# Attention and ternary feed-forward layer: four places for the sums of weights, other turns, scalings behind sums of banks, blocks written out

### What is the reference?

```python
x = L0_attn_x                                        # (4, 1024, 256) float32
z = layernorm(x)
q, k, v = (split_heads(binlin(z, W, b)) for W, b in ((Wq, bq), (Wk, bk), (Wv, bv)))   # 16 heads of 16
att = softmax(einsum('bhtd,bhsd->bhts', q, k) * 16 ** -0.5)
y = binlin(merge_heads(einsum('bhts,bhsd->bhtd', att, v)), Wp, bp)
x = x + layernorm(y)
z = layernorm(x)
h = silu(tlin(z, w1_w, w1_s)) * tlin(z, w2_w, w2_s)  # 256 -> 1024
h = gelu(tlin(h, h1_w, h1_s))                        # 1024 -> 1024
h = gelu(tlin(h, h2_w, h2_s))                        # 1024 -> 1024
x = x + layernorm(tlin(h, w3_w, w3_s))               # 1024 -> 256
```

### What was edited?

The sums get four places instead of two (two more in `v_aug`, whose scratch for the check moves to `low_bits`), with a semaphore for each pair; they are made at other turns. The load of the tail's y goes from turn 1 to 11, that of its x to turn 26. In the feed-forward part ScalarE normalises Z after `high(i, 13)`, VectorE scales and biases Z and adds x later, and all engines but TensorE's inexact branch have their 8 blocks written out.

```diff
@@
-SUM_TURNS = (2, 3, 4, 5, 6, 7, 10, 11, 12, 13, 14, 18, 19, 20, 21, 22, 23, 25, 27, 29, 31, 37, 41, 42, 45, 47, 48, 52, 54,
-             56, 58, 59)
+SUM_TURNS = (2, 3, 4, 5, 10, 11, 12, 13, 18, 19, 20, 21, 25, 27, 29, 31, 37, 38, 41, 42, 45, 47, 48, 52, 54, 55, 56, 57, 58,
+             59, 60, 61)
@@
+        def sum_at(j):
+
+            if j % 4 < 2:
+                return qk[j % 4][:, :]
+            return v_aug[:, :, :, :, :].rearrange("p q t j n -> p (q t j n)")[:, (j % 4 - 2) * HM:(j % 4 - 1) * HM]
@@
-                sp.dma_start(dst, qk[j % 2][:, :]).then_inc(sum_stored[j % 2], 16)
+                sp.dma_start(dst, sum_at(j)).then_inc(sum_stored[j // 2 % 2], 16)
@@
-                if t == 1:
+                if t == 11:
                     for i in range(2):
                         sp.wait_ge(part_stored[i], 16 * 2 * (QK // 2) * PROJECTED)
                     load_tail_y(sp, y_scr, tail_in, 0, 0)
+                if t == 26:
                     sp.dma_start(tail_in.x1[:, :, :], x_blk[0]).then_inc(tail_in.x_loaded[0], 16)
@@
-                if t == 62:
+                if t == 63:
                     turn_bits()
@@
-                dst, prior = qk[j % 2][:, :], qk[1 - j % 2][:, :]
-                if j >= 2:
-                    dve.wait_ge(sum_stored[j % 2], 16 * (j // 2))
+                dst, prior = sum_at(j), sum_at(j - 1)
+                if j >= 4:
+                    dve.wait_ge(sum_stored[j // 2 % 2], 32 * (j // 4))
@@
-                bits = v_aug[:, :, :, :, :].rearrange("p q t j n -> p (q t j n)")[:, 0:HM].bitcast(I32)
+                dve.wait_ge(low_bits_done, 4 * (QUADS - len(AT_W) + sum(c < SUM_TURNS[j] for c in AT_CHECK)))
+                bits = low_bits[:, 0:HM]
@@
-                if t == 60:
+                if t == 62:
                     dve.wait_ge(low_bits_done, 4 * QUADS)
                     dve.wait_ge(sum_checked, 2 * SUM_UNITS)
                     dve.tensor_reduce(row_bits[:, :], w_bits[:, :], AX.X, ALU.max).then_inc(bits_done, 1)
-                if t == 62:
+                if t == 63:
                     dve.wait_ge(bits_turned, 1)
@@
+                        if b + 1 == BATCH:
+                            dve.wait_ge(sum_checked, 2 * sum(s <= t for s in SUM_TURNS))
                         check_w(2 * i)
@@
-        def blocks(step, fori):
+        def blocks(step):
+
+            for i in range(BLOCKS):
+                step(i, i % 2, divmod(i + 1, BATCH_BLOCKS) if i + 1 < BLOCKS else None)
+
+        def blocks_in_loop(step, fori):
 
             step(0, 0, (0, 1))
             with fori(0, BATCH - 1) as b:
@@ (GpSimd; SyncE, ScalarE and VectorE likewise)
-            blocks(step, pool.Fori)
+            blocks(step)
@@ (TensorE)
                 form = F32R
-                blocks(step, pe.Fori)
+                blocks(step)
             with pe.Else():
                 form = F32
-                blocks(step, pe.Fori)
+                blocks_in_loop(step, pe.Fori)
@@ (ScalarE)
                 copy_z(i, 1, 1)
-                if ahead:
-                    normalise(Z, i + 1, zn, zn, z_norm)
                 high(i, 12)
                 copy_u2(i, 1, 0)
                 copy_u2(i, 1, 1)
                 high(i, 13)
+                if ahead:
+                    normalise(Z, i + 1, zn, zn, z_norm)
                 gelu(i, 1, Q22, 0)
@@ (VectorE)
-                if ahead:
-                    scale_z(i)
                 low(i, 6)
                 add_c22(i, 0, 0)
                 add_c22(i, 0, 1)
                 if ahead:
-                    bias_z(i)
+                    scale_z(i)
                 low(i, 7)
                 if ahead:
+                    bias_z(i)
                     dve.wait_ge(z_done, i + 1)
                     stats_of(Z, zn, range(TILES))
@@
                 low(i, 12)
-                if ahead:
-                    add_x(i, 1 - u, ahead[0])
                 low(i, 13)
                 add_c22(i, 1, 0)
                 add_c22(i, 1, 1)
                 if ahead:
+                    add_x(i, 1 - u, ahead[0])
                     dve.wait_ge(x1_done, i + 1)
                     stats_of(X1, x1[1 - u], range(TILES))
```

More of the change, by code:

```diff
@@ L1047, in _ @@
             store_y(HALVES - 1)
-            for slot in range(2):
-                sp.wait_ge(sum_stored[slot], 16 * SUM_UNITS // 2)
+            for pair in range(2):
+                sp.wait_ge(sum_stored[pair], 16 * SUM_UNITS // 2)
         @block.gpsimd
@@ L1749, in step @@
                     stream(i, n)
-            blocks(step, sp.Fori)
+            blocks(step)
             for a in range(TILES):
@@ L2082, in step @@
                     high_of_x1(i)
-            blocks(step, act.Fori)
+            blocks(step)
             for a in range(TILES):
@@ L2314, in step @@
                     scale_out(i)
-            blocks(step, dve.Fori)
+            blocks(step)
             last_out(BLOCKS - 1, (BLOCKS - 1) % 2)
```

### What did one profiled run look like?

How to read it: one execution, slowest core, us unless ns; L and a number is a source line. 1 busy time by engine, 2 the same in 40 slices (tenths; PEclk the granted TensorE clock), 3 DMA queues, 4 the chain that set the end, 5 groups by cost and what they waited for, 6 DMA issues and landing times.

```text
span 1237.7 us, 22032 instructions
## 1 busy us (share of the span) xinstructions
PE 1146.8 (93%) x8241; PEld 777.0 (63%) x8241; DVE 753.5 (61%) x1165; ACT 918.5 (74%) x1218; POOL 80.9 (7%) x140
## 2 busy tenths in 40 slices
PE   6799999999999938798999999999999999999997
PEld 4233333333333202223999999989999989999997
DVE  7355434543455134894776777768767677686666
ACT  6789999999999928597666676656656666666565
POOL 6000000000010000000001000000000000101000
PEclk9799999999999969799999999999999999999999
DMA  5989767976887666663232430433323303333131
GB/s 193 226 208 228 184 104 189 228 184 110 187 204 189 104 170 138 199 133 130 86 127 80 137 121 19 140 120 101 123 71 137 122 20 137 122 118 105 35 120 53
DMA packets 67049, 167.13 MB, mean 135 GB/s; under 512 B 10102, under 2 KB 27126, under 8 KB 60774
## 3 DMA queue, kind: packets, MB, share of 16 engines
q1 hardware_dynamic: 66636, 165.12, 49.5%
q10 hardware_dynamic: 288, 0.39, 0.2%
HBM read 122.18 MB, written 52.40 MB: 141 GB/s over the span
## 4 chain that ended last, share of the span: by engine, by line
PE 34%; ACT 7%; DVE 7%; issue 5%; DVEq 0%; ACTq 0%
PE ffn_ps L1861 20%; PE ffn_ps L1874 5%; PE ffn_ps L1799 4%; PE ffn_ps L1800 4%; DVE op_lo L2115 2%; ACT op_hi L1976 2%; ACT feed L2005 1%; ACT o_sb L2011 1%; ACT zn L2011 1%; ACT feed L1988 1%; DVE feed L2126 1%; DVE feed L2136 1%; DVE feed L2146 1%; PE side_ps L1774 0%; DVE feed L2133 0%
## 5 line engine op out<-in xcount | busy, mean ns | idle before, releaser
L1279 ACT ACTIVATE probs<-s_ps 128x1024 f32<-128x1024 f32 x512 | 475.8, 1101 | 66.8 <-PE s_ps L1124 66.2
L1138 PE MATMUL y_ps<-probs,v_st 128*17 128x512 f32 x2048 | 274.8, 609 | 38.5 <-DVE y_sb L1304 37.6
L1861 PE MATMUL ffn_ps<-op_hi,W 128*128 128x256 f32 x1024 | 241.2, 280 | 4.1 <-DVE feed L2152 4.1
L1861 PE MATMUL ffn_ps<-op_lo,W 128*128 128x256 f32 x1024 | 240.5, 279 | 0.0
L2115 DVE TENSOR_TENSOR op_lo<-feed,op_hi 128x1024 fp32r<-128x1024 f32 x144 | 174.7, 1222 | 95.8 <-ACT op_hi L1976 95.8
L1124 PEld LDWEIGHTS s_ps<-q_st,k_st 50*128 50x128 f32 x1024 | 88.5, 187 | 210.2 <-ACT probs L1279 169.3
L1124 PE MATMUL s_ps<-q_st,k_st 50*128 50x512 f32 x1024 | 207.3, 471 | 8.0 <-DVE y_ps L1513 7.5
L1861 PE MATMUL ffn_ps<-op_hi,sums_of_w 128*128 128x256 f32 x768 | 187.2, 284 | 12.6 <-ACT feed L1992 12.6
L1861 PEld LDWEIGHTS ffn_ps<-op_hi,W 128*128 128x128 f32 x1024 | 193.2, 189 | 5.6 <-DVE feed L2152 5.3
L1861 PEld LDWEIGHTS ffn_ps<-op_lo,W 128*128 128x128 f32 x1024 | 191.8, 187 | 0.3
L1861 PE MATMUL ffn_ps<-op_lo,sums_of_w 128*128 128x256 f32 x768 | 186.0, 283 | 0.0
(11 more groups left out here) (198 smaller groups left out, 1296.6 us busy)
## 6 DMA issues: line engine op xcount, KB each, us to landing
sums_of_w<-sum_scr SPq DMA_DIRECT2D x48, 1024.0 KB, 5.0
k_st<-qk_scr SPq DMA_DIRECT2D x90, 128.0 KB, 6.3
q_st<-qk_scr SPq DMA_DIRECT2D x90, 128.0 KB, 6.8
w_scr<-ffn_w SPq DMA_DIRECT2D x16, 704.0 KB, 7.0
W<-w_scr SPq DMA_DIRECT2D x16, 704.0 KB, 5.6
y_scr<-y_sb SPq DMA_DIRECT2D x32, 256.0 KB, 2.3
qk_scr<-y SPq DMA_DIRECT2D x24, 256.0 KB, 6.3
qk_scr<-sums SPq DMA_DIRECT2D x24, 256.0 KB, 6.9
```

Source lines behind the costliest of these rows:

```text
L1138: i = pe.matmul(y_ps[32 * j:32 * j + VCOLS, :], v_st[g % 2][:, s, VCOLS * j:VCOLS * (j + 1)], probs[(PAIRS * turn + j // 2) % PROBS][:, j ...
L1279: act.activation(probs[a % PROBS][:, :, :], s_ps[a % 3][:, :, :], ACT.Exp, scale=SCALE)\
L1861: mm = pe.matmul(dst[:, a * HB:(a + 1) * HB], w, part[slot][:, kt // 2, cols].bitcast(form), start=(fresh and kt == 0 and a == 0 and part ...
```

### How long did it take before?

| | |
|---|---|
| time, median of 3 runs | 1247.05 us |
| time of the profiled execution | 1239.36 us |
| its span | 1237.7 us |
| TensorE matmul busy | 1146.8 us (93%), 8241 instructions |
| VectorE busy | 753.5 us (61%) |
| ScalarE busy | 918.5 us (74%) |
| GpSimd busy | 80.9 us (7%) |
| mean granted TensorE clock | 0.976 of full speed |

### What was predicted before the run?

ScalarE's exponentials were taken to set the pace in the attention's last quarter, TensorE in the feed-forward part. 1247 - 33 + 1 - 16 = 1199 us, put at 1196 for constants replacing loop arithmetic, range 1184 to 1211 us.

### What happened to the run time?

New time over old: 0.9614, so faster.

| | before | after |
|---|---|---|
| time, median (lowest to highest) | 1246.97 us (1240.68 to 1247.28) | 1196.95 us (1196.0 to 1199.53) |
| runs | 4 | 4 |
| time of the profiled execution | 1239.36 us | 1199.53 us |
| its span | 1237.7 us | 1197.8 us |
| first to last feed-forward instruction of TensorE | 581.9 us to the end: 655.8 us | 551.4 us to the end: 646.4 us |

The ratio of the times is 0.9614, with a 95% interval of 0.958 to 0.9648: faster by 3.9%.

The account below looks back on a forecast made before the run.

Parts of the forecast that it names:

- The stall of 20.7 us: Attention's last batch: VectorE's copy stood behind a sum awaiting its store; with four places the first four sums wait for none.
- 33 of the 36.1 us: Attention's last batch: of TensorE's 36.1 us waiting for VectorE's copy of its y bank, 33 us come back.
- 1 us for the sums at turns 54 to 61: Attention's last batch: these sums run about as fast as the turns; 1 us was allowed as a cost.
- The remaining wait of VectorE at turn 10: Attention's last batch: some microseconds of waiting for the first stores, with until the copy at turn 17 to make up.
- 16 of them come back: Feed-forward part: of TensorE's 20.2 us of waits 16 us are saved, since some turns into the next wait.
- Constants in place of loop arithmetic: Constants may shorten a few issues more, taking the forecast from 1199 to 1196 us.
- Code loading could stop the written-out blocks: Feed-forward part: engines wait for code, 3 us on each of seven blocks; part of the slower case, slower given 0.02.
- the stalls could return in full (1255 us): Attention: second pair of places meets the stalls, nothing of 36 us returns; with code waits near 1255 us, slower given 0.02.

### Why was the prediction right, and which sizes were off?

The main cause: in the last batch of the attention VectorE no longer stands waiting for a free place for a sum of weights when TensorE needs its bank of y copied. TensorE's wait for these copies, 420 us to the end of the attention, fell from 36.1 us to 6.6 us, and the feed-forward part begins 30.5 us earlier. Two stalls, of 20.7 and 11.7 us at the copies of turns 9 and 25, made most of the 36.1 us, and TensorE waits at neither now. With the attention's part of the change alone the kernel took 0.9719 of the time before (0.968 to 0.9758), against 0.9614 for the whole.

Point by point:

- *The stall of 20.7 us comes from a store behind a quad's loads and the tail's loads, and four places with the sums at turns 2 to 5 and then at 10 take it away.* Right, and it takes all three, the places, the turns and the moved loads. With two places instead of four the ratio was 0.9705 and two stalls of 8.0 and 9.5 us were back. With four places but the sums at the turns of before it was 0.9728, with stalls of 7.2 and 11.1 us. With the tail's loads in front of the stores again it was 0.9654, with one stall of 9.9 us. (The interval of the last overlaps with that of the whole change, 0.958 to 0.9648; its feed-forward part began 3.2 us later.) A place is free only when its store has landed, and a sum waits only if its turn comes sooner than that, so places, turns and what stands ahead of the store act together.
- *33 of the 36.1 us come back, less 1 us for the sums at turns 54 to 61.* Mis-sized by little: the feed-forward part began 30.5 us earlier, where 32 were forecast. The remaining wait of VectorE at turn 10, foreseen as some microseconds, was 4.4 us, and the slack up to the copy of turn 17 took all of it but 1.3 us on TensorE. A second such wait was not foreseen: the sum of turn 25 waited 5.0 us for a store issued behind the next quad's loads, and TensorE then waited 4.1 us for the copy of turn 33. At turn 63 TensorE waited 0.3 us for the bits of the sums.
- *In the feed-forward part TensorE waited 20.2 us, 12.6 for ScalarE's copies of the product U2, 4.1 for VectorE's addition that completes the quarter C22, 3.5 at the loop's edges; 16 of them come back and the rest turns into the next wait.* This is the term that was off: it was 9.4 us. The three waits did go, but for 0.5 us, and 10.6 us appeared before the output tiles, where 0.3 us had been. The waits for C22 and at the edges came back whole, 7.6 us; of the 12.6 us for U2 only 1.8 did. VectorE's addition of x had been done while TensorE was still at the product before the additions of C22 (U3); the change put it behind the additions of C22, into the chain of statistics, GpSimd, ScalarE and VectorE that the output tiles wait for. The chain grew by 1.6 us a block, 1.06 of them because GpSimd's last step now met a subtraction of VectorE and took 1.26 us instead of 0.20. With three quarters of the addition left out the wait was 0.3 us and the ratio 0.9549, 0.65 points below the whole change.
- *Constants in place of loop arithmetic save 3 us more.* No row shows it. The loop's edges, 3.5 us, were in the 20.2 already. The written-out blocks were not tried alone; what they did is only read from the trace.
- *Code loading could stop the written-out blocks, and the stalls could return in full (1255 us).* Neither happened: the only wait of TensorE's matmuls on issue in the feed-forward part is the one of 2.8 us at its start, the same as before.

The sum of the terms was 51 us. The two traces show 39.9 us, and the medians 50 us. So the forecast of 1196 us lies next to the measured 1196.95 us largely by luck. The terms were some 11 us too large together (1.5 in the attention, 6.6 in the feed-forward part, 3 for the constants). The profile that they were read from was of an execution 7.7 us faster than the median from which they were subtracted, and the profiled execution of the kernel after was 2.6 us slower than its median.

The longer executions of the kernel before go with a lower clock. In the 14 that ran beside the experiments the span went from 1237.8 us, at a mean granted clock of 0.977, to 1252.8 us, at 0.965. Span times clock is 1207 to 1212 us in all 14, so the clock is enough to account for most of the 15 us between them. Where in the kernel it was lost is not shown, as of the kernel before only the fastest execution has a profile, and for the four that it ran beside the whole change the clock is not known. The feed-forward part is a candidate. With the orders of its second large layer put back that part took 7.7 us longer at the same matmuls because the granted clock fell in six of its blocks, while the profiled execution of the kernel before, with waits of the same length, kept full clock there.

The orders of the second large layer were worth more than their waits. Put back alone they changed TensorE's idle time by only 2.0 us, yet the ratio went from 0.9614 to 0.9708, with a mean clock of 0.980 to 0.982 in all four executions against 0.987 to 0.989 with the whole change.

### What carries over to other kernels?

When an engine serves both a critical copy and a side job that waits for a transfer, count how many turns the side job's buffer needs to come free behind the largest load in the same queue, and place buffers, turns and loads together: with any one of the three left out, stalls came back here. When a step is moved behind a critical one, look at which chain it enters and what it shifts there: an addition of 1.22 us that nothing waited for, moved into a chain that TensorE waits for, went with a wait of up to 1.5 us a block, and a collision that it brought about made most of the longer chain. And when a profile's terms are subtracted from a median, first check whether the profiled execution lies near that median.

### What did the runs show of the hardware?

**GpSimd behind VectorE.** GpSimd's multiplication of 128x4 elements takes 0.20 us, but 1.26 us when VectorE's subtraction with both inputs in SBUF (1.22 us) has started 0.01 us earlier; ScalarE, waiting for it, starts right after, so the duration is real. In each of seven blocks ScalarE waited for it, up to 2.0 us; the total was 13.8 us, against 2.1 us before and 2.6 us with three quarters of the addition of x left out. The Trainium skill, in SBUF — State Buffer, section "SBUF: two separate sides", says that VectorE and GpSimd share a port pair as an exclusive lock, which a VectorE operation with two SBUF inputs also takes against a GpSimd operation that reads SBUF, and that the later one is blocked in full. The trace agrees: 0.20 us of work ends 0.05 us after the subtraction that it met.

**The clock after a short wait.** With the orders of the second large layer put back, one wait for a copy of U2 and what followed it look like this. First TensorE's timeline, 686 to 697 us, then TensorE's busy time (first number after the length) and the granted clock (third number from the end) in slices of that stretch:

```profile
690.02 0.36 PE L1876 MATMUL ffn_ps<-op_hi,sums_of_w 128*128 128x256 f32 x1 [1.79 <-ACT feed L2007]
```

```profile
690.00:691.00 1.00, 0.98 (x7) 1.00 (x8) 1.00 (x2) 1.00 (x2) 0.00 (x0) 0.82 0.82 344
691.00:692.00 1.00, 1.00 (x7) 1.00 (x7) 1.00 (x2) 0.30 (x1) 0.00 (x0) 0.50 1.08 459
692.00:693.00 1.00, 1.00 (x6) 1.00 (x6) 0.93 (x1) 0.00 (x0) 0.00 (x0) 0.50 0.20 82
693.00:694.00 1.00, 1.00 (x7) 1.00 (x6) 0.63 (x1) 0.00 (x0) 0.00 (x0) 0.50 0.00 0
694.00:695.00 1.00, 1.00 (x10) 1.00 (x10) 0.06 (x1) 0.90 (x2) 0.00 (x0) 0.97 0.00 0
```

TensorE stood idle for 1.79 us, and from about 690.6 to 694.1 us its clock was 0.50 of full speed, that is 1.2 instead of 2.4 GHz, though it was busy all the time. It happened once in each of six blocks. The profiled execution of the kernel before had a wait of the same kind and length in its blocks and stayed at 1.00; with the attention's part alone, and the same waits, the clock fell once after such a wait and once after a wait of 2.05 us between two blocks. In the traces of the whole change and of the four kernels that kept its orders in that layer it did not fall from the second block to the last, though in four of these five TensorE waited up to 1.5 us a block at the output tiles. What decides whether it falls is not shown. The Trainium skill, in TensorE: Matmul & The Clock Gate, section "HAM oscillation — how this bites in real kernels", tells of a kernel in which a wait that returns with every tile lets the clock fall each time. The trace with the orders put back agrees, with a wait of 1.79 us. So a wait that returns with every block can cost more than its own length.
